# Cross-attention: inverse of the softmax sums by logarithm and exponential on ScalarE, product moved behind VectorE's copies

**Profile.** One profiled execution on the slowest core, in us unless ns is written; L12 is line 12 of the kernel. 1 busy time (PEld: TensorE's weight loads), 2 busy tenths in 40 slices (PEclk: granted clock), 3 DMA queues, 4 the chain that ended last, 5 costly groups with the idle time before them and its releaser, 6 DMA issues.

```text
span 1424.8 us, 22818 instructions
## 1 busy us (share of the span) xinstructions
PE 1281.1 (90%) x7682; PEld 895.2 (63%) x7682; DVE 648.2 (45%) x1518; ACT 671.5 (47%) x1741; POOL 360.5 (25%) x394
## 2 busy tenths in 40 slices
PE   7996989999468888885889999999999999999987
PEld 3554778898346566653356676666766676666665
DVE  1222520101058777773464545555455545555432
ACT  3332434343146666653355555555554555454532
POOL 2000400000312231101544334433344323442310
PEclk9997999999679999997899999999999999999999
DMA  3041659999400000000000000001001000000000
GB/s 128 15 133 29 226 179 317 329 312 328 151 8 9 9 12 6 1 2 17 1 1 1 1 1 1 0 2 45 1 16 40 21 1 8 9 8 9 0 9 22
DMA packets 57807, 85.79 MB, mean 60 GB/s; under 512 B 7484, under 2 KB 45712, under 8 KB 57712
## 3 DMA queue, kind: packets, MB, share of 16 engines
q1 hardware_dynamic: 55072, 77.36, 16.3%
q0 software_dynamic: 2640, 7.21, 1.4%
HBM read 74.33 MB, written 10.22 MB: 59 GB/s over the span
## 4 chain that ended last, share of the span: by engine, by line
PE 38%; issue 10%; POOL 3%; ACT 1%; DVE 1%; POOLq 0%; ACTq 0%; DVEq 0%; PEldq 0%
PE l_bank L1532 9%; PE l_bank L1477 8%; PE l_bank L1542 6%; PE l_bank L1498 3%; PE l_ps_o L1458 3%; PE l_ps_s L1431 3%; PE l_ps_t L1445 2%; PE l_ps_t L1490 2%; POOL l_R L1812 1%; POOL l_prob L1803 1%; PE l_bank L1522 1%; PE l_bank L1516 1%; ACT l_prob L1663 0%; POOL l_R L1825 0%; ACT l_probT L1670 0%
## 5 line engine op out<-in xcount | busy, mean ns | idle before, releaser
L1803 POOL TENSOR_TENSOR l_prob<-l_prob,l_rsum 128x768 f32<-128x768 f32 x64 | 94.0, 1469 | 424.2 <-DVE l_rsum L1889 424.2
L1477 PE MATMUL l_bank<-wqkv,l_hT 128*128 128x512 f32 x384 | 190.3, 622 | 3.8 <-ACT l_hT L1650 3.8
L1532 PE MATMUL l_bank<-l_centred,w 128*128 128x256 f32 (+1 forms) x768 | 176.9, 382 | 1.4 <-ACT l_centred L1716 1.4
L1532 PEld LDWEIGHTS l_bank<-l_centred,w 128*128 128x128 f32 (+1 forms) x768 | 131.8, 178 | 33.4 <-issue 9.8
L1663 ACT ACTIVATE l_prob<-l_prob,l_peak 128x128 f32<-128x128 f32 (+1 forms) x256 | 114.1, 448 | 73.0 <-DVE l_peak L1882 72.9
L1882 DVE CUSTOM_DVE_ANT_0 l_prob<-l_ps_s,l_mask 128x128 f32<-128x128 f32 (+1 forms) x256 | 75.9, 351 | 97.3 <-PE l_ps_s L1431 97.3
L1477 PEld LDWEIGHTS l_bank<-wqkv,l_hT 128*128 128x128 f32 x384 | 68.7, 195 | 71.3 <-issue 70.6
L1936 DVE SCALAR_TENSOR_TENSOR l_hid<-l_bank,cols,l_gelu 128x256 f32<-128x256 f32 x96 | 46.3, 482 | 119.1 <-ACT l_gelu L1724 119.1
L1072 ACT ACTIVATE h_prob<-h_ps_s,h_peak 128x256 f32<-128x256 f32 x256 | 98.6, 494 | 2.6 <-DVE h_peak L1155 2.6
L952 PE MATMUL h_ps_t<-const,h_prob 128*128 128x128 f32 x512 | 76.1, 282 | 23.0 <-DVE h_probT L1162 20.0
L1542 PE MATMUL l_bank<-l_hid,w 128*128 128x256 f32 (+1 forms) x384 | 96.2, 396 | 0.6 <-DVE l_hid L1936 0.6
(11 more groups left out here) (202 smaller groups left out, 2150.8 us busy)
## 6 DMA issues: line engine op xcount, KB each, us to landing
m_w<-W SPq DMA_DIRECT2D x46, 1024.0 KB, 7.7
wqkv<-F_wqkv SPq DMA_DIRECT2D x2, 1536.0 KB, 6.3
sorted_x<-a_zeros SPq DMA_DIRECT2D x1, 2944.0 KB, 13.2
m_b<-b SPq DMA_DIRECT2D x23, 128.0 KB, 8.5
m_xr<-sorted_x SPq DMA_DIRECT2D x23, 128.0 KB, 5.9
sorted_y<-m_y POOLq DMA_DIRECT2D x23, 128.0 KB, 6.2
w<-F_w SPq DMA_DIRECT2D x2, 1364.0 KB, 8.7
a_ctx<-ctxT SPq DMA_DIRECT2D x4, 512.0 KB, 4.7
```

Of the source, the lines that this page charges most:

```text
L1477: mm = nc.tensor.matmul(ps("qkv"[n] + str(t), unit)[:], hT[:, c, t * P:(t + 1) * P], wqkv[:, c, n * INNER:(n + 1) * INNER], start=(c == 0) ...
L1532: mm = nc.tensor.matmul(to[0:m, n * S:(n + 1) * S], w1[:, c, start:start + m], centred[:, c, :], start=(c == 0), stop=(c == C - 1))
L1803: nc.gpsimd.tensor_tensor(blocks, blocks, spread(rsum[g % 2][:, :, 1:4], P, 3), ALU.mult).then_inc(prob_done.sem, 1)
```

**Starting point.**

- median of the runs: 1425.69 us
- the profiled execution: 1426.8 us, span 1424.8 us, mean granted clock 0.963
- busy in 404 to 655 us: PE 212.8, DVE 189.1, ACT 150.6, POOL 51.4 us of 251.0
- reciprocal (DVE, L1168): 16 of them, median 1758 ns
- product behind it (DVE, L1172): 16 of them, median 425 ns
- copies of turned blocks: DVE L1162 64, mean 684 ns; ACT L1078 64, mean 585 ns
- ScalarE's idle time before L1078, for PE: 89.7 us

**Task.**

```python
q = layernorm((x_query @ Wq) by head) * SCALE
k = layernorm((x_context @ Wkv)[k] by head)
attn = softmax(einsum('bhqd,bhkd->bhqk', q, k), axis=-1)
out = einsum('bhqk,bhkd->bhqd', attn, v)
return out @ Wp + bp
...
x = x + jnp.tanh(g_xattn[1]) * _L1_xattn_ref(_layernorm(x), ctx_1024, ...)
```

**Change tried.** ScalarE computes the inverse as exp(-ln(sum)) in two instructions behind the exponentials of its ticks 0 and 2, and VectorE's product moves from before to behind the two copies of turned blocks in the same ticks. The semaphore `o_done` counts three events in a chunk instead of two.

```diff
+                def invert_sums(g):
+                    unit, c = g // Q, g % Q // 2
+                    act.wait_ge(pv_ready.sem, pv_ready.at(g, 1))
+                    act.wait_ge(o_done.sem, o_done.at(unit, 3 * c))
+                    nc.scalar.activation(rec[:], ps_o[:, S:2 * S], ACT.Ln).then_inc(o_done.sem, 1)
+                    act.wait_ge(o_done.sem, o_done.at(unit, 3 * c + 1))
+                    nc.scalar.activation(rec[:], rec[:], ACT.Exp, scale=-1.0).then_inc(o_done.sem, 1)
...
                         if is_step(g + p):
                             for j in range(1, N):
                                 exps(g + p, j)
+                        if p == 0 and is_step(g - 1):
+                            invert_sums(g - 1)
+                        if p == 2 and is_step(g + 1):
+                            invert_sums(g + 1)
                         if p == 0 and is_unit(i + 1):
                             square(i + 1)
...
                 def finish_chunk(g):
                     unit, c = g // Q, g % Q // 2
-                    dve.wait_ge(pv_ready.sem, pv_ready.at(g, 1))
-                    nc.vector.reciprocal(rec[:], ps_o[:, S:2 * S]).then_inc(o_done.sem, 1)
-                    dve.wait_ge(o_done.sem, o_done.at(unit, 2 * c + 1))
+                    dve.wait_ge(o_done.sem, o_done.at(unit, 3 * c + 2))
                     if c == 0:
                         dve.wait_ge(out_ready.sem, out_ready.at(unit - 1, 1))
                     nc.vector.tensor_tensor(oT[:, c, :], ps_o[:, 0:S], rec[:], ALU.mult).then_inc(o_done.sem, 1)
...
                         if is_step(g + p):
                             peaks(g + p)
-                        if p == 0 and is_step(g - 1):
-                            finish_chunk(g - 1)
                         if p == 1 and is_unit(i - 1):
                             add_output(i - 1)
                         if p == 2:
                             if is_unit(i + 1):
                                 copy_heads(i + 1, 0)
-                            if is_step(g + 1):
-                                finish_chunk(g + 1)
                         if p == 3 and is_unit(i + 2):
                             average_x(i + 2)
                         if is_step(g + p):
                             copy_first(g + p)
+                        if p == 0 and is_step(g - 1):
+                            finish_chunk(g - 1)
+                        if p == 2 and is_step(g + 1):
+                            finish_chunk(g + 1)
                         if p == 0 and is_unit(i + 1):
                             sum_heads(i + 1)
```

More of the change, by code:

```diff
@@ L848, in attend_heads @@
         t_ready, first_copied, last_copied = count("t_ready", N), count("first_copied", 2), count("last_copied", 2)
-        pv_ready, o_done = count("pv_ready", 1), count("o_done", 2 * C)
+        pv_ready, o_done = count("pv_ready", 1), count("o_done", 3 * C)
         out_ready, added = count("out_ready", 1), count("added", 1)
@@ L958, in values @@
                     if not odd:
-                        pe.wait_ge(o_done.sem, o_done.at(unit, 2 * c))
+                        pe.wait_ge(o_done.sem, o_done.at(unit, 3 * c))
                     pe.wait_ge(first_copied.sem, first_copied.at(g, 2))
@@ L1009, in output @@
                 def output(unit):
-                    pe.wait_ge(o_done.sem, o_done.at(unit, 2 * C))
+                    pe.wait_ge(o_done.sem, o_done.at(unit, 3 * C))
                     pe.wait_ge(q_scaled.sem, q_scaled.at(min(unit + 2, B - 1), 1))
```

**Effect.** Run time went down by 1.1%.

| | before | after |
|---|---|---|
| median of the runs | 1426.2 us (4 runs, 1422.7 to 1430.2) | 1410.3 us (4 runs, 1409.2 to 1413.7) |
| span of the profiled execution | 1424.8 us | 1409.4 us |
| from the first scores of the cross-attention to the first matmul of the local layers | 272.4 us | 259.3 us |

The ratio is 0.9891, 95% interval 0.9859 to 0.9923: about 16 us faster, and outside the predicted range. The last line of the table is worked out from starts in TensorE's timeline (400.97 to 673.33 us, and 399.26 to 658.54 us). The changed stage gave 13.1 us of the 15.4 us between the two spans. The first scores alone started at 396.2 to 402.7 us in the six profiles of this study, whose code ahead of them is the same, so the 1.7 us by which the profile after started them earlier is not put down to the change.

A forecast was written before the change was run, and what follows sets the result against it. TensorE was taken as the fullest engine, waiting mostly for VectorE's copies (20.0 us). Terms -6.2 + 2.9 - 2 = -5.3 us gave 1420.5 us, 8 times in 10 between 1414 and 1427.5 us.

The forecast's parts named there:

- In tick 2 each unit gains 0.78 us: TensorE's wait for the first copy in tick 2 falls from 1.22 to 0.44 us: 8 x 0.78 = 6.2 us gained.
- The product behind the copies gives back 0.42 us: Tick 0: product delays sum over heads, scaling and TensorE's output projection by 0.42 us in seven units, 2.9 us lost.
- ScalarE's two passes cost nothing: ScalarE: two more passes of about 0.49 us each fall into its idle time, so nothing is charged.
- The way named for the other side: Tick 0: ScalarE's passes delay squares and scaling; a unit loses 1.4 and gains 0.78 us; time about 1428 us.
- The last unit gains about 2 us on top of its 0.78: Last unit: no projection covers tick 0's reciprocal, and the final inverse takes 0.98, not 1.76 us; together about 2 us gained.

**Why the prediction was wrong.**

The kernel became 15.9 us faster by the medians (1426.2 to 1410.3 us); 5.3 us and a change within 0.5% had been forecast. The main cause of the measured gain is the last unit of the stage: of 13.1 us gained between the first scores and the local layers, 8.6 us came from the three inversions of the last unit and the end, 4.0 of them as shorter waits of TensorE and 4.6 as the higher clock at which it then ran. With only these three put back to the reciprocal ahead of the copies, the kernel took 1420.95 us.

- **In tick 2 each unit gains 0.78 us, because the copy that TensorE waits for no longer stands behind reciprocal and product.** Right in mechanism, and in size for the second to the sixth unit: the wait went from 1.22 to 0.44 us there. In the first and the seventh it went from 1.44 and 1.43 to 0.44 us, so the seven together gained 5.9 us.
- **The product behind the copies gives back 0.42 us in each of seven units, through the sum over heads and the scaling.** The chain was right, its size was not: 0.26 us in each of the six units that have an output projection in this place and are followed by another, some 1.6 us in all and not 2.9. The product delays the next VectorE start by 0.33 us (500.87 to 501.20 us), as its end overlaps with the following instruction, and the small logarithm had waited on ScalarE for a copy to end, so 0.07 us of slack was there.
- **ScalarE's two passes cost nothing.** Right, and a little cheaper than estimated: 0.43 and 0.42 us against 0.49. The squares behind them started in 0.28 us of idle time, still waiting for TensorE's projection. The way named for the other side, that the passes hold back the squares, did not happen. The exponential starts 0.02 us after the logarithm ends (498.53 after 498.08 + 0.43 us), which leaves no room for the load of a table. The Trainium skill, "ScalarE: Activation LUTs", section on table sets, has exp and ln in one set. The trace agrees.
- **The last unit gains about 2 us on top of its 0.78, from its tick 0 and the shorter final inverse: this is the step that failed.** Measured 8.6 us in place of 2.8. The larger error is a term that the prediction did not have, TensorE's clock: 4.6 us. Behind each of the three waits of 1.99, 2.00 and 2.33 us the granted clock had fallen, to a mean of 0.66, 0.56 and 0.53 of full speed over the next 3.6 to 5.0 us, so sixteen matmuls of scores took 2.09 instead of 1.15 us and the last projection 3.60 instead of 1.99. The smaller error is in the waits, 4.0 us in place of 2.8: tick 2 was priced like that of a middle unit, but in the last unit, where no queries of a next one are turned, TensorE waited 2.00 us and not 1.22. Tick 0 waited 1.99 us. Both went down to 0.44 us, and the final wait from 2.33 to 1.40. The kernel before with the idle TensorE given useless transposes in the same three waits, and nothing else changed, went from 51.9 to 47.5 us in its last unit and to 1423.6 us in all, with the granted clock at 1.00 behind all three. By the Trainium skill, "TensorE: Matmul & The Clock Gate", section on the clock gate, the array runs at 1.2 GHz when it has been idle and at 2.4 GHz when it has been busy. The trace agrees: 1.15 and 2.09 us differ by a factor of 1.8, and the means between are of stretches in which the clock came back.
- **The rows for it were there.** The 20.0 us of waiting for the copies were 25 waits, at most 2.0 us long, and 25 times 0.44 us leaves 9.0 us to be gained. The prediction read one unit from the middle of the stage and multiplied by eight; the last unit has its own pattern, and its matmuls of 2.09 us stand in the timeline of before. (The prediction's own sum, 1425.7 - 5.3, is 1420.4 and not 1420.5 us.)

What the change needs is both its halves. ScalarE's inverse with the product left ahead of the copies took 1422.8 us: the copies then wait for an inverse that is ready only behind the exponentials. The reciprocal kept on VectorE and moved behind the copies took 1439.2 us: it then delays the sum over heads and the maxima of tick 3.

Not settled: 15.9 us by the medians against 13.1 us in the stage. The interval of the ratio allows 11.0 to 20.1 us, and the start of the stage alone varies by 6.5 us between profiles of kernels that are the same up to there. Nor is it settled how often the clock falls behind such waits: each kernel was traced once, and with reciprocal and product both on VectorE behind the copies, six equal waits of 2.32 us in the middle units brought one fall. The 4.6 us are what the traces show; by the medians, filling the three waits gained 2.7 us, with an interval of 0.6 to 5.0 us.

**What to carry to other kernels.**

In a software-pipelined stage, price the first and the last unit by their own rows: work that hides a long instruction in the middle is missing there. Look at what the bottleneck does behind each wait as well as in it: when the same matmuls take twice as long there, removing the wait can give back the clock too, here 4.6 us beside 4.0 us of waiting. A long instruction moved to an idler engine helps only if its consumer also leaves the place where others queue behind it.

**What the runs showed of the hardware.**

A wait of TensorE of about 2 us can cost its clock, though it was well used until then: the granted clock was 1.00 and TensorE busy 4.69 of 5.60 us ahead of the first wait. In the last unit and behind it the fall came behind every wait of that length that was left empty: 1.99, 2.00 and 2.33 us in the kernel before, 2.06, 2.06 and 2.40 us with the last inversions put back, 2.17 us with the product ahead of the copies, and 2.33 us with reciprocal and product on VectorE behind them. It did not come behind 1.75 us, nor behind 1.40 us at the end of the changed kernel.

The length of the wait does not decide alone. With reciprocal and product on VectorE behind the copies, TensorE waited 2.32 us ahead of the output projection in six middle units, behind the same matmuls each time. The eight matmuls that followed took 3.59 us once (granted clock 0.53) and 1.97 us five times (1.00). What made the difference, no run here shows.

Twelve transposes of the identity, 1.47 to 1.53 us of work, put into the three waits of the kernel before went with a clock of 1.00 behind all three.
